# A pairwise-product tower over 32 embedding fields: batch chunks of 128 through all fields instead of halves of 256

### What does this kernel compute?

```python
e = jnp.stack([tbl_0[ids[:, 0]], tbl_1[ids[:, 1]], ..., tbl_31[ids[:, 31]]], axis=1)   # 512 x 32 x 64
p = e[:, ids_x, :]                          # 496 pairs (i < j)
q = e[:, ids_y, :]
pw = jnp.einsum('bpi,pij->bpj', p, w)       # w: 496 x 64 x 64
z = jnp.einsum('bpj,bpj->bp', pw, q)
h = jnp.concatenate([z, dense_ctx], axis=1) # 512 x 512
h = jnp.maximum(h @ W_top1 + b_top1, 0.0)   # 512 x 512
h = jnp.maximum(h @ W_top2 + b_top2, 0.0)   # 512 x 256
y = h @ W_top3
```

### What was edited?

The batch is cut into four chunks of 128 rows. The gathers run chunk by chunk through all fields, and so do the steps: 32 units for each chunk, 128 in all. A unit has eight blocks (four slots on each half of the array's rows) with 128 columns each; a unit holds as many results as a step did, and VectorE still multiplies 1024 elements per partition in one instruction (in two or three for the units that hold a pair of a field with its neighbour). Each block has a weight load of its own, so that a unit has eight product matmuls and eight sum matmuls of 128 columns in place of four and four of 256. `prod` has eight buffers instead of four, and the sums of four units are issued together. Eight units accumulate into one of four regions of `pz`, and one VectorE instruction takes a whole chunk's `pz` to `zT`. The transposes are made one, two or four at a time with one ScalarE copy for each group. The MLP of a chunk runs among the units of the next one, and the last chunk's is the tail, with VectorE taking half of the bias and relu work.

```diff
-QUADS = []
-for _k in range(KP):
-    QUADS += [(_k, _m, False) for _m in range(0, _k - 1, 2)]
-    if _k % 2:
-        QUADS.append((_k, _k - 1, True))
-NQ = len(QUADS)
-ZCH = NQ // 16
-HALVES = 2
-HB = BATCH // HALVES
-HC = HB // P
-STEPS = [(h, s) for h in range(HALVES) for s in range(NQ)]
-NS = len(STEPS)
-NG = HALVES * KP
-assert NQ == 64 and ZCH * P == FIELDS * (FIELDS - 1) // 2 + DENSE
-def blocks(s):
-    k, m, last = QUADS[s]
-    out = [(0, 0, (2 * m, 2 * k), (2 * m + 1, 2 * k)), (1, 0, (2 * m, 2 * k + 1), (2 * m + 1, 2 * k + 1))]
-    if last:
-        return out + [(0, 1, None, (2 * k, 2 * k + 1)), (1, 1, (2 * m, 2 * m + 1), None)]
-    return out + [(0, 1, (2 * m + 2, 2 * k), (2 * m + 3, 2 * k)),
-                  (1, 1, (2 * m + 2, 2 * k + 1), (2 * m + 3, 2 * k + 1))]
-def z_row(s, bank, slot, r):
-    return (s // 16) * P + 32 * (2 * bank + slot) + 2 * (s % 16) + r
+UNITS = []
+for _j in range(KP // 4):
+    for _k in range(4 * _j, 4 * _j + 4):
+        UNITS += [("four", _k, 4 * _m) for _m in range(_j)]
+        if _k % 4 >= 2:
+            UNITS.append(("a" if _k % 4 == 2 else "b", _k, 4 * _j))
+NU = len(UNITS)
+ZCH = 4
+ZU = NU // ZCH
+NS = BCH * NU
+assert NU == 32 and ZCH * P == FIELDS * (FIELDS - 1) // 2 + DENSE
+def slot_of(u, bank, slot):
+    kind, k, m = UNITS[u]
+    if kind == "four":
+        return k, m + slot, False
+    if kind == "a":
+        d = m + 1 - bank
+        return [(k, m, False), (k, m + 1, False), (k - 1, m, False), (d, d, True)][slot]
+    d = m + 2 + bank
+    return (d, d, True) if slot == 3 else (k, m + slot, False)
+def z_row(u, bank, slot, r):
+    return (u // ZU) * P + 32 * (2 * bank + slot % 2) + 2 * (2 * (u % ZU) + slot // 2) + r
 UR = 3
-PR = 4
+PR = 8
+SB = 4
 WCH = 16
-WQ = NQ // WCH
+WU = NU // WCH
 W_EARLY = 3
+MULTS = {"four": 1, "a": 3, "b": 2}
...
+GROUPS = [(0, k, 1) for k in range(KP)] + [(1, k, 2) for k in range(0, KP, 2)]
+GROUPS += [(c, k, 4) for c in range(2, BCH) for k in range(0, KP, 4)]
+NG = len(GROUPS)
+TURN = []
+for _c, _k, _n in GROUPS:
+    _t = first(_c, _k) - 1
+    if _c >= 2:
+        _t -= (_t - 1) % SB
+    TURN.append(max(-1, _t, TURN[-1] if TURN else -1))
 TURNS = {t: [g for g in range(NG) if TURN[g] == t] for t in range(-1, NS)}
+L1_AT, L2_AT, L3_AT = 9, 13, 21
...
-        pu = ps("pu", [P, UR, 2, 2, HB])
-        pt = ps("pt", [P, 2 * HB])
-        pz = ps("pz", [P, 2 * HB])
+        pu = ps("pu", [P, UR, 2, 4, P])
+        pt = ps("pt", [P, 4, P])
+        pz = ps("pz", [P, ZCH, P])
...
+        def by_vector(c, n, of):
+            return c == last and n >= of // 2
+        def l1_out(c, n):
+            if c < last or n == 0:
+                return pt[:, n, :]
+            return pu[:, (NS + 1) % UR, 0, 0, :] if n == 1 else pu[:, NS % UR, n - 2, 0, :]
+        def l2_out(c, n):
+            return pu[:, (NS + 1) % UR, 1, 0, :] if by_vector(c, n, N2) else pt[:, n, :]
...
-            for g in range(NG):
-                h, k = divmod(g, KP)
-                for x in (2 * k, 2 * k + 1):
-                    for c in range(h * HC, (h + 1) * HC):
-                        nc.gpsimd.indirect_dma_start(
-                            out=emb[:, c, x, :], out_offset=None, in_=tables[x],
-                            in_offset=bass.IndirectOffsetOnAxis(ap=idx[:, c, x:x + 1].bitcast(U32), axis=0),
-                        ).then_inc(s_emb[g], 16)
+            for c in range(BCH):
+                for x in range(FIELDS):
+                    nc.gpsimd.indirect_dma_start(
+                        out=emb[:, c, x, :], out_offset=None, in_=tables[x],
+                        in_offset=bass.IndirectOffsetOnAxis(ap=idx[:, c, x:x + 1].bitcast(U32), axis=0),
+                    ).then_inc(s_emb[c * KP + x // 2], 16)
...
             def multiply(t):
-                h, s = STEPS[t]
-                k, m, last = QUADS[s]
-                b = slice(h * HB, (h + 1) * HB)
+                c, i = divmod(t, NU)
+                kind, k, m = UNITS[i]
+                u, p = pu[:, t % UR, :, :, :], prod[:, t % PR, :, :, :]
+                def part(banks, slots, m0, m1):
+                    e = eT[:, m0:m1, cols(c)].rearrange("p (o s) b -> p o s b", o=1)
+                    e = e.broadcast_to([P, banks.stop - banks.start, slots.stop - slots.start, P])
+                    nc.vector.tensor_tensor(p[:, banks, slots, :], u[:, banks, slots, :], e,
+                                            ALU.mult).then_inc(mult_done, 1)
...
+                if kind == "four":
+                    part(slice(0, 2), slice(0, 4), m, m + 4)
+                elif kind == "a":
+                    part(slice(0, 2), slice(0, 2), m, m + 2)
+                    part(slice(0, 1), slice(2, 4), m, m + 2)
+                    part(slice(1, 2), slice(2, 4), m, m + 1)
+                else:
+                    part(slice(0, 2), slice(0, 3), m, m + 3)
+                    nc.vector.tensor_tensor(p[:, :, 3, :], u[:, :, 3, :], eT[:, m + 2:m + 4, cols(c)],
                                             ALU.mult).then_inc(mult_done, 1)
-                    nc.vector.tensor_tensor(prod[:, t % PR, 1, :, :], pu[:, t % UR, 1, :, :],
-                                            eT[:, m:m + 1, b].broadcast_to([P, 2, HB]),
-                                            ALU.mult).then_inc(mult_done, 1)
-                else:
-                    e = eT[:, m:m + 2, b].rearrange("p (o s) b -> p o s b", o=1).broadcast_to([P, 2, 2, HB])
-                    nc.vector.tensor_tensor(prod[:, t % PR, :, :, :], pu[:, t % UR, :, :, :], e,
-                                            ALU.mult).then_inc(mult_done, 1)
-            def z_rows(h, c):
-                i = h * ZCH + c
-                b = slice(h * HB, (h + 1) * HB)
+            def z_rows(c, z0, z1):
                 dve.wait_ge(s_dense, 16)
-                dve.wait_ge(sum_done, h * NQ + 16 * c + 16)
-                nc.vector.tensor_tensor(zT[:, c, b], pz[:, 0:HB], denseT[:, c, b], ALU.add).then_inc(z_out, 1)
+                dve.wait_ge(sum_done, c * NU + z1 * ZU)
+                nc.vector.tensor_tensor(zT[:, z0:z1, cols(c)], pz[:, z0:z1, :], denseT[:, z0:z1, cols(c)],
+                                        ALU.add).then_inc(z_out, 1)
...
             def products(t):
-                h, s = STEPS[t]
-                k, m, last = QUADS[s]
-                b = slice(h * HB, (h + 1) * HB)
-                if h == 0 and s % WQ == 0:
-                    pe.wait_ge(s_w[s // WQ], 16)
-                if FIRST[h * KP + k] == t:
-                    pe.wait_ge(et_ready, h * KP + k + 1)
+                c, u = divmod(t, NU)
+                if c == 0 and u % WU == 0:
+                    pe.wait_ge(s_w[u // WU], 16)
+                pe.wait_ge(et_ready, max(g for g in range(NG) if GROUPS[g][0] == c and GROUPS[g][1] <= UNITS[u][1]) + 1)
                 if t >= UR:
                     pe.wait_ge(mult_done, mults(t - UR))
-                for slot in range(2):
+                for slot in range(4):
                     for bank in range(2):
-                        e = (k if bank == 0 else m) if last and slot else k
+                        k = slot_of(u, bank, slot)[0]
                         rows = slice(EMB * bank, EMB * (bank + 1))
-                        i = nc.tensor.matmul(pu[:, t % UR, bank, slot, :], ws[rows, 2 * s + slot, :], eT[rows, e, b],
+                        i = nc.tensor.matmul(pu[:, t % UR, bank, slot, :], ws[rows, u, slot, :], eT[rows, k, cols(c)],
                                              start=True, stop=True)
                 i.then_inc(u_ready, 1)
             def sums(t):
-                h, s = STEPS[t]
-                zi, q = h * ZCH + s // 16, s % 16
+                c, u = divmod(t, NU)
                 pe.wait_ge(mult_done, mults(t))
-                if q == 0 and zi >= 1:
-                    pe.wait_ge(z_out, zi)
-                for bank in range(2):
-                    for slot in range(2):
-                        a = 2 * bank + slot
-                        i = nc.tensor.matmul(pz[32 * a:32 * a + 32, 0:HB], select[:, 30 - 2 * q:62 - 2 * q],
-                                             prod[:, t % PR, bank, slot, :], start=(q == 0), stop=(q == 15))
-                i.then_inc(sum_done, 1)
-            def layer1(h, n, chunks):
-                for c in chunks:
-                    i = nc.tensor.matmul(l1_out(h, n), w1s[:, c, n * P:(n + 1) * P], zT[:, c, h * HB:(h + 1) * HB],
-                                         start=(c == 0), stop=(c == ZCH - 1))
-                if c == ZCH - 1:
+                if u == 0 and c:
+                    pe.wait_ge(z_out, c)
+                if c == last and u == NU - ZU:
+                    pe.wait_ge(z_out, BCH)
+                for turn in range(2):
+                    q = 2 * (u % ZU) + turn
+                    for bank in range(2):
+                        for i in range(2):
+                            a = 2 * bank + i
```

(195 more changed lines are left out.)

72 lines of the change are left out of this document (42 added, 30 removed).

### What does the profiler show before the change?

The page is one execution under the profiler, slowest core; times in us unless marked ns, Lnnn a source line. Parts: engine busy times, 40 slices in busy tenths (PEclk is TensorE's granted clock), DMA queues, the critical chain, the costliest instruction groups (busy, mean ns, idle before and its releaser), DMA issues.

```text
span 403.9 us, 5035 instructions
## 1 busy us (share of the span) xinstructions
PE 256.8 (64%) x2216; PEld 152.4 (38%) x2216; DVE 156.9 (39%) x155; ACT 19.5 (5%) x47; POOL 121.2 (30%) x132
## 2 busy tenths in 40 slices
PE   0352042122100023149999999999999999999997
PEld 0130030000000020015666656655666566666664
DVE  0111100000000010006777877776778777783320
ACT  1100000000000000000000000001000000001103
POOL 5777777777777777000000000000000000000000
PEclk9997555555555555556999999999999999999999
DMA  5464444611111111000000000000000000000000
GB/s 185 132 231 133 133 129 136 224 27 29 27 26 26 26 26 26 7 0 0 2 2 2 2 0 2 2 2 2 2 2 1 2 2 2 2 0 2 0 2 0
DMA packets 7574, 15.65 MB, mean 39 GB/s; under 512 B 2817, under 2 KB 3073, under 8 KB 7298
## 3 DMA queue, kind: packets, MB, share of 16 engines
q1 hardware_dynamic: 3458, 11.15, 8.5%
q0 software_dynamic: 4096, 4.20, 5.3%
HBM read 15.34 MB, written 0.00 MB: 38 GB/s over the span
## 4 chain that ended last, share of the span: by engine, by line
PE 62%; issue 32%; POOL 4%; DMA 1%; ACT 0%; DVE 0%; DVEq 0%
PE pu L276 33%; PE pz L290 20%; POOL emb L181 4%; PE pt L256 3%; PE pt L296 2%; PE pu L296 1%; DMA emb<-in_tbl,idx 1%; PE pt L304 1%; PE pu L304 1%; DMA idx<-in_ids 0%; PE pu L311 0%; PE pt L311 0%; ACT eT L191 0%; DVE zT L239 0%; ACT y L205 0%
## 5 line engine op out<-in xcount | busy, mean ns | idle before, releaser
L231 DVE TENSOR_TENSOR prod<-pu,eT 128x1024 f32<-128x1024 f32 x112 | 133.9, 1221 | 189.1 <-remote 130.1
L276 PE MATMUL pu<-eT,ws 64*128 64x256 f32 x1024 | 142.9, 414 | 67.0 <-issue 65.9
L276 PEld LDWEIGHTS pu<-eT,ws 64*128 64x128 f32 x1024 | 97.2, 197 | 108.9 <-issue 96.5
L181 POOL DMA_INDIRECT emb<-in_tbl,idx x128 | 121.0, 945 | 41.1 <-issue 38.7
L290 PE MATMUL pz<-prod,select 128*32 128x256 f32 x1024 | 85.6, 394 | 55.6 <-issue 55.2
L290 PEld LDWEIGHTS pz<-prod,select 128*32 128x32 f32 x1024 | 30.1, 110 | 100.1 <-issue 83.0
L256 PE MATMUL pt<-identity,emb 128*128 128x128 f32 x64 | 15.6, 327 | 21.9 <-DMA emb<-in_tbl,idx 18.9
L191 ACT COPY eT<-pt 128x256 f32<-128x256 f32 x32 | 11.9, 373 | 347.6 <-PE pt L256 211.8
L224 DVE TENSOR_TENSOR prod<-pu,eT 128x512 f32<-128x512 f32 x16 | 11.1, 691 | 42.0 <-issue 32.7
L256 PEld LDWEIGHTS pt<-identity,emb 128*128 128x128 f32 x64 | 7.1, 153 | 32.6 <-issue 21.5
L226 DVE TENSOR_TENSOR prod<-pu,eT 128x512 f32<-128x512 f32 x16 | 10.9, 679 | 0.0
(11 more groups left out here) (16 smaller groups left out, 7.2 us busy)
## 6 DMA issues: line engine op xcount, KB each, us to landing
ws<-in_w SPq DMA_DIRECT2D x16, 512.0 KB, 4.9
emb<-in_tbl,idx POOLq DMA_INDIRECT x128
denseT<-in_dense SPq DMA_DIRECT2D x1, 1024.0 KB
w1s<-in_w SPq DMA_DIRECT2D x1, 1024.0 KB
w2s<-in_w SPq DMA_DIRECT2D x1, 512.0 KB
idx<-in_ids SPq DMA_DIRECT2D x1, 64.0 KB, 1.8
identity<-in_ident SPq DMA_DIRECT2D x1, 64.0 KB, 2.1
w3s<-in_w SPq DMA_DIRECT2D x1, 1.0 KB
```

The costliest lines, as they stand in the source:

```text
L181: nc.gpsimd.indirect_dma_start(out=emb[:, c, x, :], out_offset=None, in_=tables[x], in_offset=bass.IndirectOffsetOnAxis(ap=idx[:, c, x:x + ...
L231: nc.vector.tensor_tensor(prod[:, t % PR, :, :, :], pu[:, t % UR, :, :, :], e, ALU.mult).then_inc(mult_done, 1)
L276: i = nc.tensor.matmul(pu[:, t % UR, bank, slot, :], ws[rows, 2 * s + slot, :], eT[rows, e, b], start=True, stop=True)
```

### How long did it take before?

| | |
|---|---|
| median of three runs | 406.34 us |
| the profiled execution: time / span | 405.75 us / 403.9 us |
| TensorE matmul busy | 256.8 us, 64% of the span, 2216 records |
| TensorE weight load busy | 152.4 us, 38% of the span, 2216 records |
| VectorE busy | 156.9 us, 39% of the span |
| ScalarE busy | 19.5 us |
| GpSimd busy (the gathers) | 121.2 us |
| DMA | 15.65 MB, of which the gathers 4.20 MB in 4096 packets |
| mean granted TensorE clock | 0.814 |

### What was predicted before the run?

The prediction took TensorE's rate after the gather stage, from about 182 us, to bound the kernel. From 406 us it added 42 for units and took off 5 for the early start and 6 for the tail: 437 us, range 392 to 475 us.

### What happened to the run time?

New time over old: 1.0048, so close to no change.

The changed kernel took 407.26 us (406.08 to 408.15) against 405.75 us (403.0 to 406.96) for the kernel before, 35 runs each. The ratio is 1.0048, with a 95% interval of 1.0036 to 1.0059. I had predicted 437 us. The profiled execution of the changed kernel took 408.35 us, with a span of 406.5 us.

A forecast was written before the change was run, and what follows sets the result against it.

The forecast's parts named there:

- the first stage stays: GpSimd's gather stage: the same 128 gathers remain, one after the other, so TensorE still gets going at about 182 us.
- the rate behind it sets the end: Second stage: TensorE is busy without a gap at full clock, so its rate sets the end, 182 us and 222 us more.
- the products at 1.3 us a unit against 0.97 us a step: TensorE's second-stage products: doubled weight loads raise them to 1.3 us a unit, between 1.05 us side by side and 1.6 us.
- the 42 us that I had charged for the units: Second stage: a unit's products and sums cost 1.82 us against 1.47 us, times 120, adding 42 us.
- 5 us gained in the first stage: Gather stage: chunk 0's fields arrive at twice the pace, so a few more units finish before the hold-up, saving 5 us.
- 6 us given back by a shorter tail: End of the kernel: transposes and MLP cost about the same, and the shorter tail saves some 6 us.
- The other side that I had named: Gather stage: smaller chunks largely remove the hold-up, TensorE starts at some 10 us, ending near 300 us; chance of faster 0.20.
- My own lower case: TensorE's second-stage products: if weight loads for the two row halves run side by side, about 1.05 us a unit.

### Why was the prediction wrong: what two stages were worth?

**The main cause of the outcome.** The 128 gathers by index hold up the whole core until about 181 us, before the change and after it, and behind that point TensorE needs nearly the same time per unit as per step. With the gathers replaced by plain DMAs of neighbouring rows the changed kernel took 252.2 us instead of 407.3 us, and the kernel before 250.8 us instead of 405.8 us. With only half of the gathers replaced, the changed kernel took 325.1 us. The change touches neither the number of the indirect DMAs nor their pace of one in 1.25 us, and so it cannot move the release.

**Right: that the first stage stays, and that the rate behind it sets the end.** The prediction took 182 us for the first stage. VectorE is released at 182.0 us in the changed kernel and at 181.5 us before. It had left open what holds the engines. The runs show that results are there and their announcement is late: with TensorE made to wait for all gathers (418.1 us), the first products were computed by 168.8 us and used at 180.8 us. The release follows the number of indirect DMAs, at about 1.40 us each (92.8 us for 64, 180.8 us for 128).

**Wrong: the products at 1.3 us a unit against 0.97 us a step.** This is the step that failed. I read the 1.60 us in which 16 weight loads were busy as time that they need, 100 ns each, and let it bound the 128-column matmuls, at least in part. The changed kernel shows 64 loads busy for 3.68 us, 57.5 ns each, and the products at 0.95 us a unit. One load record lasts 188 ns on average there and 186 ns in the kernel before, so several are under way at once, and their busy time divided by their number is only the pace at which they follow each other. That pace went with the columns of the matmuls: 56 ns a product record for 128 columns, 109 ns for 256 columns, all at a granted clock of 1.00. Twice 56 ns is 3 ns more than 109 ns, and that is all that the doubled loads can have added. The Trainium skill ("TensorE: Matmul & The Clock Gate", section "LDWEIGHTS (loading the stationary operand)") gives columns / 1.2 ns for a load, 107 ns for 128 columns; one after the other 64 loads would take 6.8 us by that estimate, and the trace's 3.68 us contradicts it as a bound. The Trainium skill (the same page, section "The mechanism") says that a load overlaps running matmuls when it is for another row group or goes to a background weight buffer, and the blocks here alternate between the two row halves; the trace agrees in that the loads stay hidden. In the kernel before with its product matmuls split, two matmuls in a row were on the same half, and the pace was 55 to 56 ns a record there too; no run used one row half alone.

Of the 42 us that I had charged for the units, nothing came. The changed kernel needs 0.95 + 0.47 = 1.42 us a unit, and the kernel before 1.465 us a step (two steps of products and sums in 2.93 us). The units gain because each group of products has 0.20 us on top of its records, and there are 42 groups behind 182 us instead of 81: some 8 us less, against some 3 us more for the records themselves. Doubling the product records of the old kernel and nothing else made it 14 us slower (419.7 us). Of these about 11 us lie in the products (2.08 us instead of 1.93 us for two steps, 1.19 us instead of 1.06 us for one), and even they are over a quarter of the charge only; most of them are 0.1 us more on top of each group, whose cause stays open.

**Wrong in sign: 5 us gained in the first stage.** Chunk 0 does arrive twice as fast, but arrival was not the limit for long. While the gathers run, VectorE and ScalarE learn of TensorE's results at the rate of one TensorE record in 1.40 us (47.6 us for the 34 records of a unit, 22.4 us for the 16 of a step's products before). A unit has twice the product records of a step, and so six units are through their products at the release instead of eight steps. Two times 0.95 us of products and five units' sums more are left for the second stage, about 4 us.

**Wrong: 6 us given back by a shorter tail.** In the runs with plain DMAs the stretch from the last product matmuls to the end is 12.4 us instead of 16.7 us, but it holds 5.4 us less of TensorE's work (8.6 us instead of 14.0 us busy). That work has only moved among the units: over the whole MLP, TensorE needs 24.7 us against 24.5 us (its groups of matmuls, from start to start). TensorE's idle time in the tail went from 2.7 us to 3.8 us, so the tail gave nothing back.

**Left out: gaps among the units.** With the gathers in place TensorE is idle for 8.8 us behind 182 us instead of 3.7 us, and busy for 215.7 us instead of 218.2 us; the two together are 2.6 us more, the difference of the two profiled executions. Between 200 and 280 us it is idle for 4.3 us instead of 0.6 us, 3.0 us of it in products that wait for ScalarE's copy of transposes made just before them. So the changed kernel came out slower, as I had said, but not for the reason that I gave.

**The other side that I had named did not happen.** I had given 0.20 to a large gain because the hold-up might depend on how the work meets the gathers. It does not: with TensorE idle through all gathers the release came at 180.8 us, and with half of the gathers at 92.8 us. My own lower case, 1.05 us a unit of products, gives 407 us in the same sum ((1.05 + 0.52 - 1.47) x 120 = 12, and 406 + 12 - 5 - 6 = 407), the measured time. That it fits so well is luck: it charges 12 us that were not spent and takes off 11 us that were not gained.

**What stays open.** What the 1.40 us for each indirect DMA is spent on, and why the announcements of TensorE's results queue behind it, no run here shows. The data had landed, DMA moved 26 GB/s, and the plain DMAs of the same number and size do nothing of the kind. Whether the profiler's recording has a part in it isn't settled either: the pace counts every record, also the weight loads that announce nothing.

### What carries over to other kernels?

When an engine's results are ready but the engines that wait for them start tens of microseconds later ("remote" or "issue" before an instruction whose input was computed long ago), look for what else runs in that stretch, and take it out once before rearranging the work around it: here that single replacement was worth 155 us (it gathers other rows, so it is a test and no remedy), and the whole reordering nothing. Before charging for more weight loads, multiply their number by the mean time of one: if the product is well above their busy time, they overlap, and busy time over number is no price. Halving the columns and doubling the loads left TensorE's time per column within 3%. Put more work of one kind into a group, since each group of products had 0.20 us on top of its records. And count moved work as moved: a shorter tail is a gain only if the engine waits less.

### What did the runs show of the hardware that I had not expected?

- 128 indirect DMAs of 128 rows of 256 bytes hold up the signals of TensorE to VectorE and ScalarE until 181 us, 18.4 us after the last was issued; 64 do so until 92.8 us, 10.0 us after the last. Plain DMAs of the same size, from GpSimd or from SyncE, do not: TensorE was 92% busy over a span of 250 us.
- In that state the signals advance by one TensorE record (a matmul or a weight load) in 1.40 us, while a burst of records itself runs at normal speed (16 product matmul records in 2.08 us, 32 with their 32 loads in 3.79 us at 155.7 us); what followed that burst ran at the slow pace too. Single transposes were still seen 0.5 us after their start (164 to 166 us, TensorE idle until then).
- Product matmuls of 128 float32 columns, with a 64x128 weight block loaded for each record and alternating row halves, run at 56 ns a record and 0.20 us more for each group, against 109 ns and the same 0.20 us for 256 columns, so that their loads are all but hidden.
